# Thirteen of the 832 gathered tiles of each edge pass fetched row by row by SyncE and ScalarE

### Which function is being tuned?

```python
x = layernorm(x + L0(x, edge_index, W))           # mean of x[src] over dst, then [x, mean] @ W
x = layernorm(x + L1(x, edge_weight, src, dst))   # max over dst of a two-layer MLP of x[src], x[dst], w
x = layernorm(x + L2(x, edge_index))              # gated, degree-normed sum over dst of (x @ conv_w)[src]
x = layernorm(x + L3(x, edge_index))              # attention over dst: q[dst], k[src], v[src], 4 heads

# what each layer has in common, for 106250 edges sorted by dst and 6250 nodes of 128 features:
rows = table[src]                                 # one row per edge
per_edge = f(rows, table[dst])
per_node = segment_sum_or_max(per_edge, dst, 6250)
```

### What does the change do?

In 13 of the 208 batches of each pass the fourth tile is no longer gathered by GpSimd. SyncE fetches the rows of seven of these tiles, five rows with every batch, and ScalarE those of six, four rows with every batch; each row is a DMA of its own, whose address comes from a register read from `side_src`. SyncE then copies the whole tile to its place in the batch buffer, and GpSimd, in the place of the gather, waits for that copy and raises the batch's semaphore by 16. SyncE and ScalarE now run `steps`, a list written out, in place of `pipeline`. In the sum pass the pace of the gathers is loosened from 11 to 15 tiles. `keep_low` of the gate pass takes plain slices.

```diff
+SYNC_ROWS, SCALAR_ROWS = 5, 4
+SYNC_BATCHES = range(28, BATCHES, 26)
+SCALAR_BATCHES = range(46, BATCHES, 32)
+SIDE_BATCHES = sorted([*SYNC_BATCHES, *SCALAR_BATCHES])
...
+        g["side_src"] = sb("side_src", [len(SIDE_BATCHES), P], I32)
...
 def gatherer(...):
...
             if n >= PACED and (tile - behind) % BT == 0:
                 gp.wait_ge(s_pace, (tile - behind) // BT + 1)
+            if t == BT - 1 and n in SIDE_BATCHES:
+                i = SIDE_BATCHES.index(n)
+                gp.wait_ge(s_put[i % SLOTS], 16 * (i // SLOTS + 1))
+                gp.inc_swdge_sem([s_gath[k]], [16])
+                continue
             gp.indirect_dma_start(out=gath[k][:, t, :], ...).then_inc(s_gath[k], 16)
...
+class SideRows:
...
+        self.rows = [ph.sb(f"{name}_rows{k}", [P, width]) for k in range(2)]
...
+    def fetch(self, eng, n):
+        j, i = divmod(n, -(-P // self.each))
+        if j >= len(self.batches):
+            return
+        if i == 0 and j >= 2:
+            eng.wait_ge(self.s_free, self.batches[j - 2] + 1)
+        first, end, line = i * self.each, min((i + 1) * self.each, P), self.first + j
+        _, row = self.nc.values_load_multi_w_load_instructions(
+            self.src[line:line + 1, first:end], engines=[self.engine], min_val=0, max_val=N - 1, ...)
+        for p in range(first, end):
+            eng.dma_start(self.rows[j % 2][p:p + 1, :], self.table[bass.ds(row[p - first], 1), :]).then_inc(self.s_rows[j % SLOTS], 16)
+
+    def whole(self, eng, n):
+        j = self.batches.index(n)
+        eng.wait_ge(self.s_rows[j % SLOTS], 16 * P * (j // SLOTS + 1))
+        return self.rows[j % 2]
...
+class Sides:
...
+    def sync_stage(self, sp):
+        def stage(n, k, r):
+            if n in SIDE_BATCHES:
+                rows_in = (self.sync if n in SYNC_BATCHES else self.scalar).whole(sp, n)
+                slot, turn = n % len(self.gath), n // len(self.gath)
+                room(sp, self.s_free, n, len(self.gath))
+                if self.s_copied:
+                    stored(sp, self.s_copied, slot, turn)
+                sp.dma_start(self.gath[slot][:, BT - 1, :], rows_in[:, :]).then_inc(self.s_put[SIDE_BATCHES.index(n) % SLOTS], 16)
+            self.sync.fetch(sp, n)
+        return stage
+
+    def scalar_stage(self, act):
+        return lambda n, k, r: self.scalar.fetch(act, n)
...
 # edges_sum, sync
-            pipeline(sp, BATCHES, SLOTS, [(0, load), (0, fill)])
+            for i, n in enumerate([*SYNC_BATCHES, *SCALAR_BATCHES]):
+                tile = n * BT + BT - 1
+                sp.dma_start(g["side_src"][i:i + 1, :], d["src_row"][tile * P:(tile + 1) * P].rearrange("(a p) -> a p", a=1)).then_inc(s_side_src, 16)
+            sp.wait_ge(s_side_src, 16 * len(SIDE_BATCHES))
+            steps(BATCHES, SLOTS, [(0, load), (0, fill), (0, sides.sync_stage(sp))])
...
-            gatherer(gp, g, d["x"], gath, s_gath, s_go, s_turn, s_turn, 11)
+            gatherer(gp, g, d["x"], gath, s_gath, s_put, s_go, s_turn, s_turn, 15)
...
 # edges_sum, scalar; the other three passes in the same way
-            pipeline(act, BATCHES, SLOTS, [(2, copy_rows(...)), (2, store_rows(...))])
+            act.wait_ge(s_side_src, 16 * len(SIDE_BATCHES))
+            steps(BATCHES, SLOTS, [(2, copy_rows(...)), (2, store_rows(...)), (0, sides.scalar_stage(act))])
```

More of the change, by code:

```diff
@@ L492, in edge_buffers, with gatherer @@
     gath = [ph.sb(f"gath{k}", [P, BT, width]) for k in range(depth)]
-    return gath, ph.slot_sems("gath", depth), ph.sem("go")
-def gatherer(gp, g, table, gath, s_gath, s_go, s_free, s_pace, behind, s_copied=None):
+    return gath, ph.slot_sems("gath", depth), ph.slot_sems("put", SLOTS), ph.sem("go")
+def gatherer(gp, g, table, gath, s_gath, s_put, s_go, s_free, s_pace, behind, s_copied=None):
     depth = len(gath)
@@ L510, in gatherer, with __init__ @@
                 gp.wait_ge(s_pace, (tile - behind) // BT + 1)
+            if t == BT - 1 and n in SIDE_BATCHES:
[3 more added lines that the diff above has]
+                continue
             gp.indirect_dma_start(out=gath[k][:, t, :], out_offset=None, in_=table,
                                   in_offset=bass.IndirectOffsetOnAxis(ap=g["src"][:, tile:tile + 1], axis=0)).then_inc(s_gath[k], 16)
+class SideRows:
+    def __init__(self, nc, ph, g, table, width, s_free, engine, each, batches):
+        self.nc, self.table, self.s_free, self.engine, self.each, self.batches = nc, table, s_free, engine, each, batches
+        self.first = len(SYNC_BATCHES) if batches is SCALAR_BATCHES else 0
+        self.src, name = g["side_src"], "scal" if batches is SCALAR_BATCHES else "sync"
+        self.rows = [ph.sb(f"{name}_rows{k}", [P, width]) for k in range(2)]
+        self.s_rows = ph.slot_sems(name, SLOTS)
+    def fetch(self, eng, n):
[6 more added lines that the diff above has]
+        _, row = self.nc.values_load_multi_w_load_instructions(
+            self.src[line:line + 1, first:end], engines=[self.engine], min_val=0, max_val=N - 1,
+            skip_runtime_bounds_check_because="src holds numbers of nodes, as the reference's own indexing needs")
+        for p in range(first, end):
[4 more added lines that the diff above has]
+        return self.rows[j % 2]
@@ new lines, with __init__ @@
+class Sides:
+    def __init__(self, nc, ph, g, table, gath, s_put, s_free, s_copied=None):
+        self.gath, self.s_put, self.s_free, self.s_copied = gath, s_put, s_free, s_copied
+        width = gath[0].shape[2]
+        self.sync = SideRows(nc, ph, g, table, width, s_free, mybir.EngineType.SP, SYNC_ROWS, SYNC_BATCHES)
+        self.scalar = SideRows(nc, ph, g, table, width, s_free, mybir.EngineType.Activation, SCALAR_ROWS, SCALAR_BATCHES)
+    def sync_stage(self, sp):
[11 more added lines that the diff above has]
+        return lambda n, k, r: self.scalar.fetch(act, n)
@@ L532, in edges_sum @@
     with Phase(nc, "L0") as ph:
-        gath, s_gath, s_go = edge_buffers(ph, D)
+        gath, s_gath, s_put, s_go = edge_buffers(ph, D)
         mask = [ph.sb(f"mask{k}", [P, BE], BF16) for k in range(SLOTS)]
@@ L544, in edges_sum @@
         half = beside.STEPS
-        s_own, s_added = ph.sem("own"), ph.sem("added")
+        s_own, s_added, s_side_src = ph.sem("own"), ph.sem("added"), ph.sem("sidesrc")
+        sides = Sides(nc, ph, g, d["x"], gath, s_put, s_turn)
         turns = [half + j * 2 * DEEP for j in range(5)] + [BATCHES]
@@ L606, in _ @@
             setup.scalar_first(act, pX)
-            pipeline(act, BATCHES, SLOTS, [(2, copy_rows(act, back, pB, s_ret, s_back, s_out)), (2, store_rows(act, run, back, s_back, s_out))])
+            act.wait_ge(s_side_src, 16 * len(SIDE_BATCHES))
+            steps(BATCHES, SLOTS, [(2, copy_rows(act, back, pB, s_ret, s_back, s_out)), (2, store_rows(act, run, back, s_back, s_out)), (0, sides.scalar_stage(act))])
             all_stored(act, s_out)
@@ L794, in edges_max @@
         s_own, s_kept = ph.sem("own"), ph.sem("kept")
+        sides = Sides(nc, ph, g, g["tab"], gath, s_put, s_sent)
         run = g["run"].rearrange("(p t) f -> p t f", p=P)
@@ L805, in load_seed @@
                 sp.dma_start(seed[k][:, :].rearrange("p (t f) -> p t f", t=BT), seeds[:, bass.ds(n * BT, BT), :]).then_inc(s_seed[k], 16)
-            pipeline(sp, BATCHES, SLOTS, [(0, load_seed), (0, mask_load(sp, g["same"], same, s_same, s_dest)),
-                                          (2, mask_load(sp, g["fresh"], fresh, s_fresh, s_max))])
+            steps(BATCHES, SLOTS, [(0, load_seed), (0, mask_load(sp, g["same"], same, s_same, s_dest)),
+                                   (2, mask_load(sp, g["fresh"], fresh, s_fresh, s_max)), (0, sides.sync_stage(sp))])
         @block.gpsimd
         def _(gp):
-            gatherer(gp, g, g["tab"], gath, s_gath, s_go, s_sent, s_turns, 7)
+            gatherer(gp, g, g["tab"], gath, s_gath, s_put, s_go, s_sent, s_turns, 7)
         @block.tensor
@@ L883, in _ @@
                 act.activation(g["xT"][:, n * BE:n * BE + m], pB[n % 2][:, 0:m], ACT.Identity, bias=g["c1"][:, 0:1]).then_inc(s_kept, 1)
-            pipeline(act, BATCHES, SLOTS, [(1, relu), (4, copy_rows(act, back, pB, s_ret, s_back, s_out)),
-                                           (4, store_rows(act, run, back, s_back, s_out))])
+            steps(BATCHES, SLOTS, [(1, relu), (4, copy_rows(act, back, pB, s_ret, s_back, s_out)),
+                                   (4, store_rows(act, run, back, s_back, s_out)), (0, sides.scalar_stage(act))])
             all_stored(act, s_out)
@@ L895, in edges_gate @@
     with Phase(nc, "L2a") as ph:
-        gath, s_gath, s_go = edge_buffers(ph, W2)
+        gath, s_gath, s_put, s_go = edge_buffers(ph, W2)
         slot = lambda name, width=BE, dtype=F32, p=HID: [ph.sb(f"{name}{k}", [p, width], dtype) for k in range(SLOTS)]
@@ L918, in edges_gate @@
         aside = g["sent"].rearrange("(p t) f -> p t f", p=P)
+        sides = Sides(nc, ph, g, g["tab_h"], gath, s_put, s_turn, s_aside)
```

(20 more changed lines are left out.)

### Where does the old version spend its time?

How to read it: one execution, slowest core, us unless ns; L and a number is a source line. 1 busy time by engine, 2 the same in 40 slices (tenths; PEclk the granted TensorE clock), 3 DMA queues, 4 the chain that set the end, 5 groups by cost and what they waited for, 6 DMA issues and landing times. The chain is left out here.

```text
span 5230.1 us, 85420 instructions
## 1 busy us (share of the span) xinstructions
PE 3409.5 (65%) x19032; PEld 2633.1 (50%) x19032; DVE 3498.6 (67%) x6921; ACT 1575.6 (30%) x3699; POOL 3954.3 (76%) x4525
## 2 busy tenths in 40 slices
PE   4444443355666666664888888877664688878881
PEld 3333333343444444443666666656663566666661
DVE  6555322235888888874777777789995666666666
ACT  1111111132222222251222222248873122222226
POOL 7777677767777777767777777779997777777774
PEclk7555556578888888885555555569997677777775
DMA  7555556525777777735777777769994677676762
GB/s 235 184 185 183 170 182 184 184 85 177 208 209 209 208 209 203 211 115 141 176 177 176 177 176 177 177 194 321 326 310 124 203 214 218 210 218 211 218 209 72
DMA packets 804106, 1015.41 MB, mean 194 GB/s; under 512 B 230791, under 2 KB 509457, under 8 KB 803988
## 3 DMA queue, kind: packets, MB, share of 16 engines
q1 hardware_dynamic: 454068, 466.36, 29.3%
q0 software_dynamic: 144320, 323.10, 24.5%
q10 hardware_dynamic: 205600, 224.71, 12.2%
HBM read 652.13 MB, written 361.61 MB: 194 GB/s over the span
## 5 line engine op out<-in xcount | busy, mean ns | idle before, releaser
L511 POOL DMA_INDIRECT L_gath<-in_x,src x832 | 788.9, 948 | 267.6 <-issue 223.2
L511 POOL DMA_INDIRECT L_gath<-tab,src x832 | 796.7, 958 | 256.6 <-issue 248.1
L511 POOL DMA_INDIRECT L2a_gath<-tab_h,src x832 | 789.5, 949 | 253.9 <-issue 249.0
L511 POOL DMA_INDIRECT L_gath<-tab_kv,src x832 | 788.5, 948 | 253.6 <-issue 237.5
L646 ACT ACTIVATE L_back<-L_pB 128x512 f32<-128x512 f32 x624 | 366.0, 586 | 935.9 <-PE L_pB L617 898.8
L629 DVE TENSOR_TENSOR_SCAN L_acc<-L_mask,L_acc,L_pT 128x512 f32<-128x512 bf16 x207 | 264.7, 1279 | 547.2 <-PE L_pT L575 546.6
L575 PE MATMUL L_pT<-ident,L_gath 128*128 128x128 f32 x832 | 223.7, 423 | 542.2 <-DMA L_gath<-in_x,src 538.4
L617 PE MATMUL L_pB<-ident,L_acc 128*128 128x128 f32 x2496 | 511.7, 344 | 0.5 <-DVE L_acc L869 0.5
L617 PEld LDWEIGHTS L_pB<-ident,L_acc 128*128 128x128 f32 x2496 | 403.2, 182 | 157.7 <-issue 154.7
L705 POOL TENSOR_SCALAR L_hoth<-c_row,c_high,c_ew 128x49 f32<-128x49 bf16 x832 | 442.7, 563 | 28.6 <-POOLq L119 28.6
L575 PEld LDWEIGHTS L_pT<-ident,L_gath 128*128 128x128 f32 x832 | 144.8, 211 | 617.7 <-DMA L_gath<-in_x,src 510.8
(11 more groups left out here) (286 smaller groups left out, 7543.7 us busy)
## 6 DMA issues: line engine op xcount, KB each, us to landing
run<-L_back ACTq DMA_DIRECT2D x416, 256.0 KB, 3.9
L_seed<-seed SPq DMA_DIRECT2D x416, 256.0 KB, 4.6
run<-L_back ACTq DMA_DIRECT2D x208, 264.0 KB, 2.7
seed<-L_zeros SPq DMA_DIRECT2D x208, 256.0 KB
sent<-L2a_gath ACTq DMA_DIRECT2D x208, 256.0 KB, 3.1
L_sent<-sent SPq DMA_DIRECT2D x208, 256.0 KB, 4.6
run<-L_back SPq DMA_DIRECT2D x208, 256.0 KB, 4.5
L_mask<-same SPq DMA_DIRECT2D x208, 128.0 KB, 3.2
```

Source lines behind the costliest of these rows:

```text
L511: gp.indirect_dma_start(out=gath[k][:, t, :], out_offset=None, in_=table, in_offset=bass.IndirectOffsetOnAxis(ap=g["src"][:, tile:tile + 1 ...
```

### How long did it take before?

| | before |
|---|---|
| median of 3 runs, us | 5235.55 (5232.64 to 5236.98) |
| profiled execution, us | 5231.83 |
| its span, us | 5230.1 |
| GpSimd busy, us | 3954.3 (76%) |
| VectorE busy, us | 3498.6 (67%) |
| TensorE busy, us | 3409.5 (65%) |
| ScalarE busy, us | 1575.6 (30%) |
| hardware queue of SyncE, share of 16 DMA engines | 29.3% |
| software queue (GpSimd), share | 24.5% |
| hardware queue of ScalarE, share | 12.2% |

### What was expected?

GpSimd was taken to bound all four edge passes; 49 us from 52 removed gathers, minus 9 at the first pass's start and 4 for late attention copies, gave 36 us gained, so 5200 us, range 5165 to 5300 us.

### Faster or slower?

New time over old: 1.0091, so slower.

| | before | after |
|---|---|---|
| median, us | 5233.8 (8 runs) | 5280.5 (5279.5 to 5288.1, 8 runs) |
| ratio | | 1.0091, 95% interval 1.0080 to 1.0102 |
| profiled span, us | 5230.1 | 5281.4 |
| GpSimd busy, us | 3954.3 | 3902.1 |

The account below looks back on a forecast made before the run.

Parts of the forecast that it names:

- GpSimd bounds the passes, and a missing gather is worth its 1.25 us: All four edge passes: GpSimd's gathers set the pace; 13 fewer per pass, 52 in all, save 65 us.
- Raising the semaphore costs 0.3 us: GpSimd, in place of each removed gather: wait and semaphore raise put at 0.3 us, the issue gap, without a measured price.
- The term of 49 us: All four passes: 52 removed gathers at 0.95 us each, after 0.3 us for each semaphore raise.
- The sum pass loses 9 us at its start: First pass: SyncE issues 13 index loads before the first mask, about 7 us plus 2 us of landing, minus 9 us.
- The copies come late in the attention pass, a few microseconds, minus 4: Attention pass: the copies' buffer comes free only three gathers before they are needed, minus 4 us.
- SyncE's budget, 4.9 us of 5.0 in the max pass, decides: Max pass: three loads 1.6 us, five rows 2.3 and reads 1 make 4.9 us, just inside the 5.0 us batch.
- The forecast of the other side, 5300 us: Max pass: 0.8 us per row with read makes 5.6 us batches, costing 110 us; slower by over 0.2% had chance 0.29.
- Five rows 2.3 us, five reads perhaps 1 us: SyncE per max-pass batch: five row loads at 0.4 to 0.5 us each, 2.3 us, and five register reads perhaps 1 us.

### Why the prediction had the wrong sign

The kernel was forecast at 5200 us, 0.6% faster, and took 5280.5 us, 0.9% slower. The main cause is the attention pass: it took 1117.7 us instead of 1041.0. SyncE, filled nearly to the batch's 5.0 us by fetching rows, also has to wait there for a buffer in front of each copy, and so what stands behind the copy in its list, the load of the rims (the first and last rows of a group's runs), comes late for TensorE. TensorE's waits for the rims rose from 32.1 to 192.7 us, and GpSimd, which may run only five tiles ahead of TensorE, stops with it. With the fetches alone this pass took 1048.0 us, with the copies and their waits alone 1031.7 us, with neither 1039.4 us; with both, 77.4 us more than the parts add up to. With the attention pass put back the kernel took 5198.2 us against 5226.1 us of the kernel before on that chip.

- **GpSimd bounds the passes, and a missing gather is worth its 1.25 us.** Right. The max pass fell by 18.0 and the gate pass by 16.2 us, where 13 x 1.25 = 16.3. (The 1.25 us were given for all passes but the first; the max pass's own row gives (796.7 + 256.6) / 832 = 1.27.)
- **Raising the semaphore costs 0.3 us.** Too much: where the copy is in, as always in the max and gate passes, the idle time from the last gather before a copied tile to the first behind it is 0.30 us, the same as between any two gathers. The term of 49 us should have been 65.
- **The sum pass loses 9 us at its start.** The delay was 8.9 us, as SyncE's first mask goes out at 34.43 us and before at 25.56 us, but by luck: it was put together of about 7 us for issuing 13 loads and 2 us for their landing, and they took 4.07 and 4.8 us. Its effect was sized wrong. The 41.7 us of waits for the transposes were read as a queue that would grow by the delay; they were 99 waits, so 29.7 us of them were the usual gap of 0.3 us, and one of 10.3 us in the middle of the pass was most of the rest. What happened instead is that GpSimd reached the first copied tile at 151.8 us and waited until 173.3. SyncE's queue in the sum pass:

```profile
25.57 4.07 SPq L626 DMA_DIRECT2D side_src<-in_src_row  x13
34.43 0.35 SPq L846 DMA_DIRECT2D L_mask<-same  x1
...
168.23 0.35 SPq L846 DMA_DIRECT2D L_mask<-same  x1
...
169.16 0.53 SPq L574 DMA_DIRECT2D L_gath<-L_sync_rows  x1
```

It goes through 28 batches in 168.23 - 34.43 = 133.8 us, 4.8 us each. Before, it went from batch 4 to batch 16 in steps of 2.8 us and from then on only as fast as its buffers came free: from 30 to 170 us it waited 101.7 us for VectorE's scans, after the change 1.6 us. It starts late and can't catch up with a GpSimd that needs 5.0 us and began at 5.3 us. GpSimd:

```profile
150.52 0.94 POOL L521 DMA_INDIRECT L_gath<-in_x,src  x1 [0.30 <-issue]
173.28 0.94 POOL L521 DMA_INDIRECT L_gath<-in_x,src  x1 [21.82 <-issue]
```

With that tile given back to GpSimd, a wait of 20.75 us stood at the next copied tile, where it had been 3.64 us, and the pass gained only 5.3 us. So this pass came out at +6.5 us instead of the forecast of about -3.

- **The copies come late in the attention pass, a few microseconds, minus 4.** This step failed, and it is the one that turned the sign. With it the pass was forecast to gain 13 x 0.95 - 4 = 8 us, and it lost 76.7. The step looked only at who waits for the copy, GpSimd, and that term was next to nothing: the idle time at the copied tiles of the attention pass is 0.30 us in front of the next gather, once 0.59. It did not look at who issues the copy. SyncE takes its list in order, so its wait of 5.4 us for the buffer (4622.82 to 4628.19 us) holds up everything behind it. The Trainium skill's page "DMA: Bandwidth & Descriptors", section "Anatomy of one DMA — SWDGE (gpsimd) path", puts it as a rule: a semaphore wait takes place on the sequencer that issues the DMA, ahead of dispatch, and not in the DMA engines. The trace agrees with that: nothing of SyncE's list goes out in those 5.4 us, and the copy leaves 0.1 us after VectorE has ended with the buffer. The rims' load leaves 7.65 us behind the copy, 4.4 us of which are SyncE's reads and rows.
- **SyncE's budget, 4.9 us of 5.0 in the max pass, decides.** The budget was the right quantity to ask for, but it was asked in the wrong pass. In the max pass batches of mostly 4.3 to 5.6 us on SyncE cost nothing visible (the pass gained 18.0 us). In the attention pass the same fetches leave next to no slack (a batch takes SyncE 4.1 to 4.4 us, the one with masks and rims 7.1, so 19.4 to 19.7 of the 20.0 us for four), and there one load, the rims, is needed within a batch or two of its issue: TensorE waited up to 3.0 us for it even before. The forecast of the other side, 5300 us, was near the measured time, but by a mechanism that did not occur: it had the max pass slow on every batch.
- **Five rows 2.3 us, five reads perhaps 1 us.** Rows took 1.9 to 2.0 us, a little less; the reads had a median of 1.5 us in the max and attention passes, half as much again, and 2.4 us behind a copy of the attention pass.

That SyncE is the link is shown twice. With SyncE fetching first and waiting after, the same work took 5234.5 us, and the attention pass 1077.8 us. With one register read instead of five per batch the kernel took 5223.5 us, and the pass 1059.1 us. TensorE's waits for the rims fell with it, from 192.7 to 156.5 and 118.1 us. ScalarE's work was the same in all three, and the DMA engines moved the same packets (823069, 823069 and 823064), so neither ScalarE nor traffic explains what was won back. But these two passes are still 37.5 and 18.8 us longer than the parts add up to, and what holds them is not shown. What part of the 8.6 us that fetching alone costs in this pass is SyncE's and what ScalarE's was not tried. Nor was it tried to issue the copies from another queue, or to take back by itself the looser pace of the sum pass.

### What carries over to other kernels?

Work that is moved to an engine with idle time takes that engine's slack, and the slack is what absorbs its waits. Before moving both a steady load and a wait to an engine whose work is a list in order, look at what stands behind the wait in that list and how soon somebody needs it, in each stage by itself: here two of four stages gained by it, one came out a little longer, and the fourth lost more than the others gained. A copy that must wait for a buffer belongs behind work that needs no wait, or, which was not tried here, on a list in which nothing urgent follows. And a total of waits means little without their count: 41.7 us in 99 waits were mostly the normal gap.

### What did the runs show of the hardware?

- GpSimd's raising of a DMA semaphore in the place of a gather takes no time that the profile shows: the idle time around it stays 0.30 us.
- A DMA of one row takes SyncE 0.39 us of issue (five in 1.93 us), no less than the 0.35 us of a whole seed load of 256 KB, and 0.32 us when all five rows take their address from one register (five in 1.60 us). ScalarE issues four in 1.64 us. Thirteen loads of 512 B in a row took SyncE 4.07 us, 0.31 us each.
- Five register reads ahead of them take SyncE mostly 0.93 or 1.48 us behind a seed or mask load in the attention and max passes, 1.4 to 2.6 us behind a copy of the attention pass, and mostly 1.3 to 2.4 us in the sum pass; with one read it is 0.69 us behind a seed load. Why they take longer in some places stays open. The Trainium skill's page "Runtime: NRT & Kernel Launch", section "Instruction fetch mechanics", gives about 200 ns for a register loaded from HBM; here the indices lie in SBUF, and behind a seed load four reads more cost 0.25 to 0.8 us, which is 0.06 to 0.2 us each.
- The 6656 extra row DMAs and the 52 copies raised the packets of SyncE's queue from 454068 to 468750 and its share of the DMA engines from 29.3% to 29.8%, and those of ScalarE's from 205600 to 211744. The traffic to and from HBM was 192 GB/s after 194 before. The loss is not one of bandwidth: with the same packets and one register read instead of five the attention pass was 58.6 us shorter.
